# Parts of the queries and keys stored one by one, and the causal parts in buffers of their own

### Which function is being tuned?

```python
# x: (4, 1024, 128) float32
xn = layernorm(x)
x = x + attn0(xn) + moe0(xn)                   # layer 0: causal attention, 16 experts, top 2
xn = layernorm(x)
x = x + attn1(xn) + ffn1(xn)
# attn1: 16 heads of 8, no mask
q, k, v = split_heads(xn @ w_q.T * s_q + b_q), ...
attn = softmax(q @ k.T / sqrt(8)); ctx = attn @ v; return ctx @ w_o.T * s_o + b_o
# ffn1: c = rmsnorm(xn) @ w_down; 16 heads of 4, rotary, causal
q, k, v = rope(split(c @ wq)), rope(split(c @ wk)), split(c @ wv)
xr = xn + softmax(where(causal, q @ k.T / sqrt(4), -inf)) @ v @ w_up
# and a mixture of 8 experts, top 2, of 256 wide, on rmsnorm(xr)
```

### What was edited?

The item that stores all three parts of a kind is cut in three, one for each part, and the schedule places each behind its own part. The first of the causal parts no longer goes into a buffer that a store of kind 0 reads: the causal parts get buffers in tmp3 and tmp4, and ScalarE's wait for the stores is gone. The first fetch of a sorted mixture, which writes tmp3 and tmp4, waits instead until the causal parts of its window are stored. In the schedule the assumed durations of the stores and of `stack_in` change too (2.7 to 5.0 us for one `stack_in`), and with them the times given to the search of the window's order. The waits for earlier stacks are made once, ahead of part 0.

```diff
--- before.py
+++ after.py
@@ -791,17 +791,22 @@
         two = do("ACT", "second_parts", 2.0, do("DVE", "second_parts", 2.4, one))
         three = do("ACT", "third_parts", 2.0, do("DVE", "third_parts", 2.4, two))
         w.op("POOL", ("stage_v", PER * b), 0.6, v)
-        out = w.op("SP", ("parts_out", b, 0), 2.0, three, lands=2.5)
-        near = w.op("SP", ("stack_in", PER * b), 2.7, out, lands=4.0)
-        far = w.op("SP", ("stack_in", PER * b + 1), 2.7, near, lands=5.0)
+        out = w.op("SP", ("parts_out", b, 0, 0), 1.8, one)
+        out = w.op("SP", ("parts_out", b, 0, 1), 1.8, two, out)
+        out = w.op("SP", ("parts_out", b, 0, 2), 3.6, three, out, lands=5.0)
+        near = w.op("SP", ("stack_in", PER * b), 5.0, out, lands=3.5)
+        far = w.op("SP", ("stack_in", PER * b + 1), 5.0, near, lands=5.0)
         vc = do("DVE", "v_c", 0.9, do("PE", "v_c", 1.0, c, closed), var)
         qk = do("DVE", "qk_c", 1.3, do("PE", "qk_c", 1.8, c, v), vc)
         rot = chain(w, "before", b, "DVE", (("rotate0", 1.4), ("rotate1", 1.4), ("rotate2", 1.4)), qk)
         tc = do("ACT", "turn_c", 1.1, do("PE", "turn_c", 1.0, rot, vc), two)
-        p0 = do("ACT", "parts_c0", 1.0, tc, out)
+        p0 = do("ACT", "parts_c0", 1.0, tc)
         p1 = do("ACT", "parts_c1", 1.0, do("DVE", "parts_c1", 1.2, p0))
         p2 = do("ACT", "parts_c2", 1.0, do("DVE", "parts_c2", 1.2, p1))
-        w.op("SP", ("stack_in", PER * b + 2), 2.7, w.op("SP", ("parts_out", b, 1), 3.0, p2, far, lands=2.5), lands=4.0)
+        out = w.op("SP", ("parts_out", b, 1, 0), 2.0, p0, near)
+        out = w.op("SP", ("parts_out", b, 1, 1), 2.0, p1, out)
+        out = w.op("SP", ("parts_out", b, 1, 2), 2.0, p2, out, lands=2.5)
+        w.op("SP", ("stack_in", PER * b + 2), 5.0, out, far, lands=4.0)
         taken, at = [tc, qk], None
         for i in range(len(PIECES[0])):
             at = w.op("PE", ("piece", PER * b, i), 0.22, near, tc, qk, taken[-2], at)
@@ -931,6 +936,7 @@
         heads_outT, t_norm, xn0 = tT, heads_out, tmp[2]
         xnT, k_val, q_val, cT, turned, qk_c = tmp[0], tmp[1], tmp[2], tmp[3], tmp[3], tmp[4]
         parts = [tmp[5 + n // 2][:, n % 2 * HALF:(n % 2 + 1) * HALF].bitcast(BF16) for n in range(2 * PARTS)]
+        parts_c = [tmp[4][:, 0:HALF].bitcast(BF16), tmp[4][:, HALF:].bitcast(BF16), tmp[3][:, 0:HALF].bitcast(BF16)]
         fill = [heads_out[:, n * HALF:(n + 1) * HALF].bitcast(BF16) for n in range(2)]
         o_sb = [tmp[1][:, 0:HALF], tmp[1][:, HALF:]]
 
@@ -1187,28 +1193,26 @@
                     for g in range(SORT_GROUPS):
                         sp.dma_start(block_rows(sorted_x[n], g), in_blocks(heads_out, g)).then_inc(s["cleared"], 16)
 
-            def parts_out(b, kind):
-                if b:
+            def parts_out(b, kind, part):
+                if b and part == 0:
                     last = PER * b - PER + GROUPS * kind + GROUPS - 1
                     for G in range(last - RING + 1, last + 1):
                         sp.wait_ge(stack_loaded[G % RING], loaded(G))
-                done = 3 * PARTS * b + (2 * PARTS if kind else 0)
-                for part in range(PARTS):
-                    if kind == 0:
-                        last = part == PARTS - 1
-                        slots = slice(PARTS * part, PARTS * (part + 1) - last), slice(part, PAIRED, PARTS)
-                        for n, scratch in enumerate((scratch_q[0], scratch_k[0])):
-                            sp.wait_ge(s["part_done"], done + 2 * part + n + 1)
-                            to, src = scratch[:, slots[n], :], parts[2 * part + n]
-                            sp.dma_start(to, src.unsqueeze(1).to_broadcast([P, PARTS - last, S])).then_inc(s["parts_stored"], 16)
-                            if last:
-                                sp.dma_start(scratch_rest[n][:, 0, :], src).then_inc(s["parts_stored"], 16)
-                    else:
-                        rows = HEADS * HDC
-                        sp.wait_ge(s["part_done"], done + part + 1)
-                        sp.dma_start(scratch_q[1][:, part, :], parts[part][0:rows, :]).then_inc(s["parts_stored"], 16)
-                        for shift in range(PARTS):
-                            sp.dma_start(scratch_k[1][shift, :, (part - shift) % PARTS, :], parts[part][rows:2 * rows, :]).then_inc(s["parts_stored"], 16)
+                if kind == 0:
+                    last = part == PARTS - 1
+                    slots = slice(PARTS * part, PARTS * (part + 1) - last), slice(part, PAIRED, PARTS)
+                    for n, scratch in enumerate((scratch_q[0], scratch_k[0])):
+                        sp.wait_ge(s["part_done"], 3 * PARTS * b + 2 * part + n + 1)
+                        to, src = scratch[:, slots[n], :], parts[2 * part + n]
+                        sp.dma_start(to, src.unsqueeze(1).to_broadcast([P, PARTS - last, S])).then_inc(s["parts_stored"], 16)
+                        if last:
+                            sp.dma_start(scratch_rest[n][:, 0, :], src).then_inc(s["parts_stored"], 16)
+                else:
+                    rows = HEADS * HDC
+                    sp.wait_ge(s["part_done"], 3 * PARTS * b + 2 * PARTS + part + 1)
+                    sp.dma_start(scratch_q[1][:, part, :], parts_c[part][0:rows, :]).then_inc(s["parts_stored"], 16)
+                    for shift in range(PARTS):
+                        sp.dma_start(scratch_k[1][shift, :, (part - shift) % PARTS, :], parts_c[part][rows:2 * rows, :]).then_inc(s["parts_stored"], 16)
 
             def stack_in(G):
                 b, kind, g = batch_of(G), kind_of(G), G % GROUPS
@@ -1477,8 +1481,7 @@
                 if k == 0:
                     for n in range(2):
                         pool.wait_ge(block_stored[n], groups_stored(n, b + 1, 0))
-                    pool.wait_ge(s["turned_ready"], min(WINDOW_OF[b], B - 1) + 1)
-                    pool.wait_ge(s["tc_psum"], min(WINDOW_OF[b], B - 1) + 1)
+                    pool.wait_ge(s["parts_stored"], parts_done(min(WINDOW_OF[b], B - 1), 1))
                     if b:
                         pool.wait_ge(s["mix_ready"], 2 * b)
                 at = bass.IndirectOffsetOnAxis(ap=slot_of[b][:, choice * T + t:choice * T + t + 1], axis=0)
@@ -1734,7 +1737,7 @@
 
                 src = (q_val, k_val, q_val)[which]
                 dve.wait_ge(s["part_done"], done)
-                dve.tensor_tensor(src[:], src[:], parts[(2 * part, 2 * part + 1, part)[which]], ALU.subtract).then_inc(s["left_done"], 1)
+                dve.tensor_tensor(src[:], src[:], parts_c[part] if which == 2 else parts[2 * part + which], ALU.subtract).then_inc(s["left_done"], 1)
 
             def before(b, stage):
                 norm = norms[1]
@@ -1987,7 +1990,7 @@
                     act.wait_ge(s["routes_stored"], 16 * (routed_before(b + 1, 0) + 1))
                 if (which, part) == (0, 0) and combined_before(b):
                     act.wait_ge(s["out_stored"], 16 * 2 * combined_before(b))
-                act.activation(parts[(2 * part, 2 * part + 1, part)[which]], src[:], ACT.Copy).then_inc(s["part_done"], 1)
+                act.activation(parts_c[part] if which == 2 else parts[2 * part + which], src[:], ACT.Copy).then_inc(s["part_done"], 1)
 
             def before(b, stage):
                 if stage in ("moments", "var_c"):
@@ -2023,7 +2026,6 @@
                     act.activation(q_val[:], XA[:], ACT.Copy).then_inc(s["tc_used"], 1)
                 elif stage == "parts_c0":
                     act.wait_ge(s["tc_used"], b + 1)
-                    act.wait_ge(s["parts_stored"], parts_done(b, 0))
                     part_of(2, 0, b)
                 elif stage in ("parts_c1", "parts_c2"):
                     part_of(2, int(stage[-1]), b)
```

### Where does the old version spend its time?

How to read it: one execution, slowest core, us unless ns; L and a number is a source line. 1 busy time by engine, 2 the same in 40 slices (tenths; PEclk the granted TensorE clock), 3 DMA queues, 4 the chain that set the end, 5 groups by cost and what they waited for, 6 DMA issues and landing times.

```text
span 1917.0 us, 36936 instructions
## 1 busy us (share of the span) xinstructions
PE 1791.3 (93%) x13947; PEld 810.1 (42%) x13947; DVE 1339.1 (70%) x1896; ACT 1214.5 (63%) x2347; POOL 373.6 (19%) x656
## 2 busy tenths in 40 slices
PE   6989999999898999999989999999869999999999
PEld 3664322244464322344555222344545222344656
DVE  6768698786478898775668888771545888781345
ACT  2352478888551577878542677888735688887721
POOL 2002200000045100000066000000266223300342
PEclk9999999999799999999899999999989999999999
DMA  6233610110052210110154010100174112100131
GB/s 200 73 119 90 173 29 18 29 36 3 24 168 85 61 29 18 29 36 3 33 175 124 8 29 23 31 20 14 43 198 119 32 37 63 44 20 13 44 98 56
DMA packets 97201, 117.23 MB, mean 61 GB/s; under 512 B 13048, under 2 KB 54968, under 8 KB 96768
## 3 DMA queue, kind: packets, MB, share of 16 engines
q1 hardware_dynamic: 93952, 108.58, 20.4%
q0 software_dynamic: 3072, 6.30, 1.1%
HBM read 71.67 MB, written 42.37 MB: 59 GB/s over the span
## 4 chain that ended last, share of the span: by engine, by line
PE 73%; DVE 7%; issue 5%; ACT 5%; POOL 3%; SPq 3%; DMA 2%; ACTq 0%; POOLq 0%; DVEq 0%
PE ps L2428 20%; PE ps L2398 18%; PE ps L2355 10%; PE ps L2257 4%; PE ps L2298 3%; PE ps L2287 3%; PE ps L2519 3%; ACT prob L2044 3%; DVE late_max L1819 2%; DVE row_max L1819 2%; PE ps L2342 1%; PE ps L2439 1%; PE ps L2536 1%; PE ps L2171 1%; PE ps L2214 1%
## 5 line engine op out<-in xcount | busy, mean ns | idle before, releaser
L2044 ACT ACTIVATE prob<-ps 128x512 f32<-128x512 f32 (+1 forms) x1664 | 843.9, 587 | 225.6 <-PE ps L2398 178.1
L1819 DVE TENSOR_REDUCE row_max<-ps 128x2 f32<-128x1024 f32 (+3 forms) x512 | 567.2, 1118 | 130.5 <-PE ps L2355 86.3
L2398 PE MATMUL ps<-q_stack,k_stack 80*128 80x512 bf16 (+5 forms) x1792 | 466.9, 367 | 20.9 <-ACT prob L2044 10.2
L1819 DVE TENSOR_REDUCE late_max<-ps 128x2 f32<-128x1024 f32 (+3 forms) x384 | 416.3, 1084 | 73.1 <-PE ps L2355 47.6
L2428 PE MATMUL ps<-prob,v_ones 128*32 128x512 f32 (+3 forms) x4608 | 458.1, 484 | 9.3 <-ACT prob L2044 5.5
L2355 PE MATMUL ps<-k_stack,q_stack 64*128 64x512 bf16 (+4 forms) x1792 | 306.7, 365 | 22.7 <-DMA q_stack<-scratch_rest 11.2
L2398 PEld LDWEIGHTS ps<-q_stack,k_stack 48*128 48x128 bf16 (+2 forms) x1792 | 118.9, 96 | 352.1 <-ACT prob L2044 246.9
L2355 PEld LDWEIGHTS ps<-k_stack,q_stack 64*128 64x128 bf16 (+1 forms) x1792 | 81.3, 93 | 299.4 <-DVE row_max L1819 112.6
L1979 ACT ACTIVATE prob<-ps 128x512 f32<-128x512 f32 (+1 forms) x86 | 51.2, 596 | 202.9 <-PE ps L2287 202.8
L2428 PEld LDWEIGHTS ps<-prob,v_ones 128*32 128x32 f32 x4608 | 102.1, 110 | 130.1 <-issue 59.4
L2257 PEld LDWEIGHTS ps<-wd,prob 128*128 128x128 f32 (+1 forms) x832 | 108.6, 196 | 50.0 <-issue 35.1
(11 more groups left out here) (234 smaller groups left out, 1753.5 us busy)
## 6 DMA issues: line engine op xcount, KB each, us to landing
spread_w<-scratch_r SPq DMA_DIRECT2D x128, 128.0 KB, 2.9
k_stack<-scratch_k SPq DMA_DIRECT2D x32, 256.0 KB
q_stack<-scratch_q SPq DMA_DIRECT2D x32, 256.0 KB
scratch_q<-tmp SPq DMA_DIRECT2D x8, 768.0 KB
scratch_k<-tmp SPq DMA_DIRECT2D x8, 768.0 KB
k_stack<-scratch_k SPq DMA_DIRECT2D x96, 64.0 KB
q_stack<-scratch_q SPq DMA_DIRECT2D x96, 64.0 KB
scratch_k<-tmp SPq DMA_DIRECT2D x36, 128.0 KB
```

Source lines behind the costliest of these rows:

```text
L1819: dve.tensor_reduce((nm_late if lo else nm[G % 2])[:, t, j], both, AX_X, ALU.max).then_inc(s["ring_used"], 1)
L2044: act.activation(to, src, ACT.Exp, scale=SCALES[kind_of(G)]).then_inc(s["p_ready"], 1)
L2398: ins[n] = pe.matmul(dst[n][:, to], with_rest(k_stack, G, head)[:, kc * P:(kc + 1) * P], with_rest(q_stack, G, head)[:, lo:hi], start=k == ...
```

### How long did it take before?

| | before |
|---|---|
| median of 3 runs | 1917.72 us (1913.46 to 1918.71) |
| the profiled execution | 1918.81 us, span 1917.0 us |
| granted TensorE clock, mean | 0.974 of full speed |
| TensorE matmuls busy | 1791.3 us, 93% |
| VectorE busy | 1339.1 us, 70% |
| ScalarE busy | 1214.5 us, 63% |
| GpSimd busy | 373.6 us, 19% |
| the chain that ended last | TensorE 73%, VectorE 7%, issue 5%, ScalarE 5%, DMA queue of SyncE 3%, DMA 2% |

### What did the forecast say?

TensorE, 93% busy, was taken to bound the kernel. A shorter drain (3.6 us) and shorter store issues (about 2 us), together 5.6 us, with reordering at plus or minus 4 us, gave 1911.5 us, range 1902 to 1921.

### Did it help?

Change in run time: -0.37%.

| | before | after |
|---|---|---|
| median | 1917.31 us (5 runs) | 1908.89 us (5 runs, 1907.1 to 1911.47) |
| ratio, 95% interval | | 0.9963, 0.9949 to 0.9978 |
| span of the profiled execution | 1917.0 us | 1909.7 us |
| groups 1 to 4 of batches 1 and 2, profiled | 157.62 and 157.56 us | 156.15 and 156.14 us |

A forecast was written before the change was run, and what follows sets the result against it.

The forecast's parts named there:

- The change can gain only in one place, the 9.3 us wait ahead of the last window: At the start of the last window TensorE waits 9.3 us for the first stacks; elsewhere the openings hide their stores.
- 5.6 us from the earlier stacks of batch 3, capped by the 9.3 us of idle time: Opening of batch 3: parts stored one by one save 3.6 us of draining and about 2 us of store issues.
- The causal parts are needed long after; I count nothing: Causal parts no longer wait for the stores, but their stacks are needed long after, so no gain was counted.
- The changed durations reorder every window, plus or minus 4 us: New assumed durations reorder every window a little: plus or minus 4 us, centred a little on the good side.
- SyncE may be held by a store that waits for its part: Strongest way to a slower kernel: an early store holds up sorted-mixture loads and stores; with worse window order, 1925 us.
- the later wait of the fetch: The sorted mixture's fetch waits later, but this falls behind GpSimd's scatters and was to cost nothing.

### Why the time came out as forecast, and the reasons did not

Forecast were 1911.5 us, 1902 to 1921; measured 1908.89 us, ratio 0.9963. The number was near by luck: the place that was to give all of it gave no share that could be shown, and the gain came from orders that the forecast had put at plus or minus 4 us, with their centre near nothing.

**The main cause.** The gain of 0.37% comes from the new order of the engines' queues and of SyncE's DMA issues, which the schedule makes out of parts that are stored one by one. With all the new orders but the causal parts in their old buffers and behind the old waits, the kernel measured 0.9959 of the time before (0.9943 to 0.9976), the whole gain. With the buffers of their own and the old orders it measured 0.9988 (0.9967 to 1.0009), no difference that can be told; the intervals leave room for a share of the buffers of some 3 us. The new assumed durations alone gave 1.0002 (0.9984 to 1.0019). So more is needed than they: the split stores, or the links that changed with them (the first causal part no longer listed behind the stores, the causal stores behind the first stack read and not the second). Which of these is not shown.

How the orders save time is shown only in part. TensorE's six waits for DMAs, 17.0 us, are gone, but other waits grew, and its idle time fell only from 125.7 us in the profile before to 121.5 us in that of the new orders with the old buffers; the other 2.9 of the 7.1 us between these two executions were busy time. The waits for DMAs alone don't tell the gain either: with one of 9.8 us back the kernel kept it, and with the new durations alone 10.9 us of such waits were left in place of 17.0, and nothing was gained. The granted clock carries a large part. In 72 executions of the kernel before, beside the experiments, its mean went from 0.970 to 0.981, with 1.5 us less of span for each 0.001. The mean over those was 0.974, over the changed kernel's five 0.979, and over ten with the new orders in the old buffers 0.978: by that slope, an estimate, 5.6 to 6.5 of some 9 us of mean span go with the clock. What raised it, the waits that are gone or something else in the orders, is not shown.

**"The change can gain only in one place, the 9.3 us wait ahead of the last window": this step failed.** The profile before had six such waits in the openings of the batches, and the prediction had looked up only the longest. In the opening of batch 0 TensorE stood 3.8 us for the row maxima, whose DMAs stood 5.0 us in SyncE's queue behind the third group's stack read. The causal stores now go 41 us earlier (155.5 us in place of 196.7) and that read 34 us earlier (172.0 in place of 206.3), and the wait is gone. It was worth nothing that could be shown: with this opening in its old order, the wait back at 3.0 us, the first group ended at 265.6 us, against 265.5. With the opening of batch 3 put back into the old order, its 9.8 us wait included, the kernel still measured 0.9960 (0.9941 to 0.9979).

**"5.6 us from the earlier stacks of batch 3, capped by the 9.3 us of idle time": the stores shrank as forecast, and the time did not follow.** The 5.6 us were 3.6 for a shorter drain behind the last store and about 2 for the issues of the last lot. From the first store of the third parts to the first stack read it took 12.2 us before and 6.6 after: 5.5 us less. The prediction held the order of everything else fixed, though. The stacks were read 25 us earlier, because the schedule also moved the chain of this opening ahead of more of the sorted mixture, and the opening became only 1.3 us shorter between the two profiled executions: 9.3 us of waiting were replaced, for the most part, by 6.5 us for GpSimd, whose placing of batch 2 stood ahead of a product that TensorE needed. With the placing moved away that wait went too, and the opening still took 273.0 us in its one profiled execution, as TensorE's clock was lower. In the total no share of this opening could be shown: with it back in the old order, its 9.8 us wait included, the kernel measured 0.9960 (0.9941 to 0.9979).

**"The causal parts are needed long after; I count nothing": incomplete.** Their own stacks are needed late, but their stores share a queue with the third group's stack read and the row maxima, which are needed sooner; in batch 0 that order held the row maxima up, as told above. That it cost time in the total is not shown.

**"The changed durations reorder every window, plus or minus 4 us": this term was mis-sized, and it was the subject.** All new orders together, those of the openings included, were worth 0.9959, nearly 8 us; the new durations alone, nothing (1.0002). The stretches of the windows of batches 1 and 2 took 1.5 us less each, in every profiled execution with their new order, but about 0.8 of that is work that the new order puts outside the stretch. With these window orders alone the kernel gained nothing (1.0014, 0.9996 to 1.0032), and with the old ones put back in the changed kernel nothing was lost (0.9954, 0.9934 to 0.9973). The profiled openings moved the other way in both: with the new windows alone that of batch 2 took 267.2 us for 261.1, at a clock of 0.93 for 0.95. One execution each does not show that the windows did it.

**"SyncE may be held by a store that waits for its part": it was held, and no harm came of it.** In the opening of batch 3 each part's first store went out about 1.1 us after the start of its pair of parts on ScalarE, and from 1360 to 1378 us SyncE stood 5.0 + 4.7 = 9.7 us for parts, but TensorE waited for no DMA. Nor did the later wait of the fetch cost time that could be seen: with the old wait back, 0.9959.

**What stays open.** How the 7 us divide. The opening of batch 0, those of batches 1 and 2 with their windows, and that of batch 3 were each put back alone, and the kernel kept 0.9958 to 0.9961 each time. If the shares added up, at least one of these should have lost 2 to 3 us; the intervals, 3 to 4 us to a side, are as wide as that. Two new openings out of the four were in every kernel that had the gain. Nor is it shown what sets how long the clock stays low in an opening. Between the executions with the longest and the shortest time at the low clock (new windows alone, old windows in the changed kernel; spans 1920.0 and 1903.9 us) TensorE's busy time in the four openings and the tail differs by 1170.6 - 1155.8 = 14.8 us. About 4 of these are missing records of the second (an estimate from two executions in one order, 1 us for each opening) and 1.6 is work that its windows keep; some 9 of the 16.1 us are left.

The kernel with the new orders in the old buffers had two executions of 8507.67 and 5517.64 us among twelve, which no other kernel had, and nothing here tells why.

### What carries over to other kernels?

Before you say that a wait is the only one, add up all waits of its kind over the span: here the longest was 9.3 of 17.0 us. Then compare the whole idle time, and not the rows that went: all 17.0 us went, and TensorE was idle for only 4.2 us less. A bulk transfer that nobody needs soon can hold up a small urgent one (here the row maxima, 5.0 us) that stands behind it in the same queue; whether that costs time is told by putting it back. Lay one execution beside one only for differences larger than those between two executions of one order. Where a schedule is made by a program, a changed item or duration is a change of all orders; compare those, and hold one part of them fixed at a time, before you credit the part that you meant to change.

### What did the hardware show that was not expected?

TensorE's clock followed the waits and took part of what they cost or gave back. In and behind the 9.33 us wait of the kernel before, which ended at 1417.77 us, it stood at half (0.50, 1.2 GHz) all through 1408 to 1424 us, with 5.70 us of work in it:

```profile
1408.00:1424.00 16.00, 5.70 (x18) 2.16 (x17) 5.51 (x5) 2.94 (x5) 7.06 (x19) 0.50 0.94 183
```

After the change the 6.5 us wait did the same from 1392 to 1408 us, less deeply:

```profile
1392.00:1408.00 16.00, 8.60 (x37) 4.59 (x38) 8.66 (x7) 8.08 (x16) 12.64 (x27) 0.68 0.60 148
```

The Trainium skill, "TensorE: Matmul & The Clock Gate" (Part 1: The HAM clock gate), says that the clock of the array is set by how busy TensorE has lately been, and halves when it idles; the two stretches agree. Cutting the span into stretches of 3 us and adding up (1 - granted clock) x 3 us gives 50.2 us before, 44.8 us after, 54.6 us with the new windows alone and 35.9 us with the old windows in the changed kernel, whose spans were 1917.0, 1909.7, 1920.0 and 1903.9 us.

The stretches at full clock repeat closely between kernels: groups 1 to 4 of batch 0 took 156.08 to 156.10 us in all eleven kernels, and those of batches 1 and 2 157.55 to 157.62 us wherever they had the old order. The openings, where the clock falls, do not. The opening of batch 2 in the changed order took 260.05 us at 0.97 in the changed kernel, and 264.80 us at 0.94 where only the order of batch 0's opening, almost 600 us earlier, was another. Busy time of TensorE is also short of records in some profiles: 155.5 us (x1312) in six of them and 152.8 us (x1295) in the other five, the changed kernel's among them, for the same work of batch 0 in the same 156.1 us. The openings of these five lack about 6 matmuls each, 1 us. So busy times are to be compared only between profiles with the same number of records.
